# Attention stage: PE transposes of x, a bias product and pairwise row additions replaced by VectorE work; one product of the exp stages issued earlier

### Which function is being tuned?

```python
# attention (layer 1), encoding_bias = adj
q, k = heads(x @ Wq.T), heads(x @ Wk.T)
v = heads(x @ Wv.T + bv)
a = einsum('bnhd,bmhd->bhnm', q, k) * SCALE + adj[:, None]
a = where(all(a == 0, axis=-1)[..., None], -inf, a)
a = nan_to_num(softmax(a, axis=-1))
o = einsum('bhnm,bmhd->bnhd', a, v).reshape(B, N, 384) @ Wo.T + bo
x = _layernorm(x + o)

# exp layers (two of them)
u = u_left * triu(adj) + u_right * triu(adj, 1).T      # u_left = h (h W_left)^T / temper
w = exp(u) * adj
ctx = (w / (w.sum(-1, keepdims=True) + 1e-10)) @ (h @ W_lin.T + b_lin)
h = relu((ctx - mean) / (std(ctx, ddof=1) + 1e-3) * ln_a + ln_b)
```

### What does the change do?

In the attention stage x is loaded in 32-row blocks (four transfers a graph, as the other stages do) and VectorE's block transpose turns it in SBUF; PE's three transposes of x are gone, ScalarE's high part reads SBUF, and the low part moves from VectorE to GpSimd. The bias of v leaves PE and is added by VectorE as v is taken out of its bank, which ScalarE did. VectorE's four operations on three heads become twelve on one head, each with a row sum as a second result, and GpSimd's two pairwise additions and VectorE's reduction of them are gone. Reciprocals and the weights kept are made in two halves of the heads. One small operation on [128, 1] (nmr2) becomes a tensor_scalar. In the exp stages `ahead` (chunk 0 of the next pair) is called before the other products of the odd round and not after them, one of GpSimd's two small operations for the standard deviation is folded into VectorE's, and the other comes before the low part of the weights in odd rounds. Some waits at the stages' hand-overs move.

```diff
+            load_blocks(sp, x[:, sl], src, K, c + 4, S(f"blocks{sl}"))            # attention, sync
-            sp.dma_start(x[:, sl], tile_of(src, K, c + 4)).then_inc(S(f"loaded{sl}"), 16)
...
     def values(pe, K, c):
-        core.bias_product(pe, bV[:, 0:D], 3)
         for kt in range(KT):
             last = mm3(pe, bV[:, 0:D], [t[:, kt] for t in xT_of(c)], [wh[:, 2, kt], wl[:, 2, kt]],
-                       False, kt == KT - 1)
+                       kt == 0, kt == KT - 1)
...
-    def transpose_x(pe, K, c):
-        ...
-        for kt in range(KT):
-            last = pe.transpose(bT[:, kt * N:(kt + 1) * N], x[:, c % U, kt * 128:(kt + 1) * 128], core.ident[:, :])
...
     def scalar(act, K, c):
-        if is_live(K, c - 1):
-            act.wait_ge(S("v_ps"), T("v_ps", K, c - 1))
-            act.activation(v[:, (c - 1) % 2], bV[:, 0:D], ACT.Copy).then_inc(S("v"), 1)
         if is_live(K, c + 3):
-            act.wait_ge(S("xT_ps"), T("xT_ps", K, c + 3))
-            act.activation(xT_of(c + 3)[0], tiles(bT), ACT.Copy).then_inc(S("xT_hi"), 1)
+            act.wait_ge(S("xT32"), T("xT32", K, c + 3))
+            act.wait_ge(S("v_ps"), T("v_ps", K, c - 1))
+            act.activation(xT_of(c + 3)[0], xT32[:, (c + 3) % 2], ACT.Copy).then_inc(S("xT_hi"), 1)
...
     def gpsimd(pool, K, c):
-            pool.wait_ge(S("rkeep"), T("rkeep", K, c - 1))
             for r in range(R):
+                pool.wait_ge(S("rkeep"), T("rkeep", K, c - 1, per=2, extra=-1 if r < 2 else 0))
...
+        if is_live(K, c + 3):
+            pool.wait_ge(S("xT_hi"), T("xT_hi", K, c + 3))
+            pool.tensor_tensor(xT_of(c + 3)[1], xT32[:, (c + 3) % 2], xT_of(c + 3)[0].bitcast(fp32), ALU.subtract)\
+                .then_inc(S("xT_lo"), 1)
...
-            pool.tensor_tensor(half[:, :, :], a[:, :, 0:N // 2], a[:, :, N // 2:N], ALU.add).then_inc(S("half"), 1)
-            pool.wait_ge(S("half"), T("half", K, c))
-            pool.tensor_tensor(quarter[:, :, :], half[:, :, 0:N // 4], half[:, :, N // 4:N // 2], ALU.add).then_inc(S("quarter"), 1)
...
+    def kept_weights(dve, K, c, k):
+        m, heads = hs[:, c % 2], slice(HEADS // 2 * k, HEADS // 2 * (k + 1))
+        dve.wait_ge(S("exp_parts"), T("exp_parts", K, c, per=R, extra=-2 if k == 0 else 0))
+        dve.reciprocal(m[:, RI, heads], m[:, ES, heads]).then_inc(S("rinv"), 1)
+        dve.wait_ge(S("extreme"), T("extreme", K, c))
+        dve.wait_ge(S("rinv"), T("rinv", K, c, per=2, extra=k - 1))
+        dve.scalar_tensor_tensor(m[:, RK, heads], m[:, EX, heads], 0.0, m[:, RI, heads], op0=ALU.not_equal, op1=ALU.mult)\
+            .then_inc(S("rkeep"), 1)
...
     def vector(dve, K, c):
+        if is_live(K, c - 1):
+            dve.wait_ge(S("v_ps"), T("v_ps", K, c - 1))
+            dve.tensor_tensor(v[:, (c - 1) % 2], bV[:, 0:D], bias_v[:, :], ALU.add).then_inc(S("v"), 1)
...
-        if is_live(K, c + 3):
-            dve.wait_ge(S("xT_hi"), T("xT_hi", K, c + 3))
-            dve.tensor_tensor(xT_of(c + 3)[1], tiles(bT), xT_of(c + 3)[0].bitcast(fp32), ALU.subtract)\
-                .then_inc(S("xT_lo"), 1)
...
-                dve.scalar_tensor_tensor(a[:, part], tiles(banks[r]), scale,
-                                         adj[:, c % U].unsqueeze(1).to_broadcast([128, KT, N]),
-                                         op0=ALU.mult, op1=ALU.add).then_inc(S("a_parts"), 1)
+                for ct in range(KT):
+                    i = KT * r + ct
+                    last = dve.scalar_tensor_tensor(a[:, i], banks[r][:, ct * N:(ct + 1) * N], scale, adj[:, c % U],
+                                                    op0=ALU.mult, op1=ALU.add, accum_out=hs[:, c % 2, SUM, i:i + 1])
+                last.then_inc(S("a_parts"), 1)
...
-            dve.wait_ge(S("quarter"), T("quarter", K, c))
-            dve.tensor_reduce(m[:, SUM], quarter[:, :, :], AX.X, ALU.add).then_inc(S("sum"), 1)
+            dve.wait_ge(S("max_parts"), T("max_parts", K, c, per=R))
+            dve.tensor_tensor(hs[:, c % 2, EX], hs[:, c % 2, SUM], hs[:, c % 2, NM], ALU.logical_or).then_inc(S("extreme"), 1)
...
+            kept_weights(dve, K, c, 0)
+        if is_live(K, c + 4):
+            dve.wait_ge(S(f"blocks{c % U}"), B("blocks", K, c + 4, U, 64))
+            dve.wait_ge(S("xT_lo"), T("xT_lo", K, c + 2))
+            dve.transpose(xT32[:, c % 2].rearrange("p a b -> p (a b)"), x[:, c % U]).then_inc(S("xT32"), 1)
         if is_live(K, c - 2):
             dve.wait_ge(S("rstd2"), T("rstd2", K, c - 2))
-            dve.scalar_tensor_tensor(col(c, NMR2), col(c, AG2), -1.0, col(c, RSTD2), op0=ALU.mult,
-                                     op1=ALU.mult).then_inc(S("nmr2"), 1)
+            dve.tensor_scalar(col(c, NMR2), col(c, AG2), col(c, RSTD2), -1.0, ALU.mult, ALU.mult)\
+                .then_inc(S("nmr2"), 1)
+        if is_live(K, c):
+            kept_weights(dve, K, c, 1)
...
     def products(pe, K, c):                                   # exp stages
+        ahead(pe, K, c)
...
-            pool.tensor_tensor(col(c, VE), col(c, AG + 1), core.scalar(UNBIASED), ALU.mult).then_inc(S("var1"), 1)
-            pool.wait_ge(S("var1"), T("var1", K, c - 2))
-            pool.tensor_tensor(col(c, SD), col(c, VE), core.scalar(SQRT), ALU.pow).then_inc(S("sigma"), 1)
+        if c % 2 == 1:
+            deviation(pool, K, c)
+            weights_lo(pool, K, c)
+        else:
+            weights_lo(pool, K, c)
+            deviation(pool, K, c)
...
-    ph.programs = Programs(sync, (context, products, ahead), scalar, gpsimd, vector)
+    ph.programs = Programs(sync, (context, products, nothing), scalar, gpsimd, vector)
```

More of the change, by code:

```diff
@@ L21 @@
 AX = mybir.AxisListType
-SCALARS = [-0.5, 0.5, 1e-12, 1e-5, float(D) / (D - 1)]
-INV_SQRT, SQRT, EPS_INNER, EPS_OUTER, UNBIASED = range(5)
+SCALARS = [-0.5, 0.5, 1e-12, 1e-5]
+INV_SQRT, SQRT, EPS_INNER, EPS_OUTER = range(4)
 LAST = (G - U) // 2
@@ L85, in _ @@
                 setup_sync(core, sp)
+                sp.dma_start(attn.bias_v[:, :], core.bias_in[3].unsqueeze(0).to_broadcast([128, D]))\
+                    .then_inc(core.sem("bias_v"), 16)
                 run(sp, [(s.sync,) for s in stages])
@@ L274 @@
 RINGS = {"d": {"x": ("xT32", 1), "adj": ("delta", 1), "res": ("y", 1)},
-         "a": {"x": ("xT_ps", 1), "adj": ("a_parts", 4), "res": ("y", 1)},
+         "a": {"x": ("xT32", 1), "adj": ("a_parts", 4), "res": ("y", 1)},
          "e": {"x": ("xT32", 1), "adj": ("mask_r", 1), "res": ("y", 1)}}
@@ L370, in o_free, with nothing @@
             eng.wait_ge(self.prev.sem(f"stored{c}"), self.prev.moved("stored", LAST, U - 2 + c, 2, 16))
+def nothing(eng, K, c):
+    pass
 def mm3(pe, out, lhs, rhs, first, last):
@@ L473, in scores_and_turned @@
             pe.wait_ge(*prev.every("h_lo"))
+        if ph.follows("e", K, c, at=1):
             pe.wait_ge(*prev.every("w"))
@@ L780, in context, with ahead, g_hi, h_hi @@
             pe.matmul(bC[c % 2][:, 0:D + 2], el, hh, start=False, stop=True).then_inc(S("ctx"), 1)
+    def ahead(pe, K, c):
+        if isinstance(K, int) and K == 0 and c == -1:
+            core.weights_ready(pe, n)
+        if ph.follows("a", K, c, at=-1):
+            pe.wait_ge(*prev.every("a_parts", per=HEADS // KT))
+        if c % 2 == 1 and is_live(K, c + 1):
+            first_chunk(pe, K, c + 1)
+    def g_hi(act, K, c, j):
+        if is_live(K, c):
+            act.wait_ge(S("u_ps"), T("u_ps", K, c - 1))
+            act.wait_ge(S("g_ps"), P2("g_ps", K, c, per=KT, extra=j - 2))
+            act.activation(chunk(g[0], j), bG[j][:, :], ACT.Copy).then_inc(S("g_hi"), 1)
+    def h_hi(act, K, c):
+        if is_live(K, c):
+            act.wait_ge(S("h_ps"), T("h_ps", K, c))
+            act.activation(h[0][:, c % 2, 0:D], bH[:, 0:D], ACT.Copy).then_inc(S("h_hi"), 1)
     def products(pe, K, c):
+        ahead(pe, K, c)
         if ph.follows("a", K, c, at=1):
@@ L804, in products @@
             last.then_inc(S("u_ps"), 1)
[L806 to L824, removed]
     def scalar(act, K, c):
@@ L857, in scalar, with weights_lo, deviation @@
                            scale=col(c - 3, RSTD2)).then_inc(S("o"), 1)
+    def weights_lo(pool, K, c):
+        if is_live(K, c - 1):
+            pool.wait_ge(S("eT_hi"), T("eT_hi", K, c - 1))
+            pool.tensor_tensor(eTs[1][:, (c - 1) % 2], ea[:, :], eTs[0][:, (c - 1) % 2].bitcast(fp32), ALU.subtract).then_inc(S("eT_lo"), 1)
+    def deviation(pool, K, c):
+        if is_live(K, c - 2):
+            pool.wait_ge(S("agg"), T("agg", K, c - 2))
+            pool.tensor_tensor(col(c, SD), col(c, AG + 1), core.scalar(SQRT), ALU.pow).then_inc(S("sigma"), 1)
     def gpsimd(pool, K, c):
-        core.next_split(pool, core.split_lo, n, K, c)
         if is_live(K, c):
@@ L909, in ctx_moments @@
             dve.wait_ge(S("bn"), T("bn", K, c - 2))
-            dve.tensor_scalar(col(c, RS), bC[c % 2][:, D:D + 1], 1e-10, None, ALU.add).then_inc(S("rsum"), 1)
```

(60 more changed lines are left out.)

### What does the profiler show before the change?

How to read it: one execution, slowest core, us unless ns; L and a number is a source line. 1 busy time by engine, 2 the same in 40 slices (tenths; PEclk the granted TensorE clock), 3 DMA queues, 4 the chain that set the end, 5 groups by cost and what they waited for, 6 DMA issues and landing times.

```text
span 3016.1 us, 75904 instructions
## 1 busy us (share of the span) xinstructions
PE 2891.2 (96%) x21504; PEld 2810.0 (93%) x21504; DVE 2420.2 (80%) x7053; ACT 1664.3 (55%) x4667; POOL 2303.6 (76%) x3265
## 2 busy tenths in 40 slices
PE   8999997999999998899998899998999999999998
PEld 8999997899999998899998898988999999999997
DVE  7999996777777776666666777777888888999998
ACT  5555555888887874444443444444544444555554
POOL 5877775888888887777776888887766666777777
PEclk9999999999999999999999999999999999999999
DMA  5333332222222223333334444443322223333332
GB/s 150 89 94 92 93 96 72 71 62 70 61 69 61 66 64 89 71 77 77 77 76 114 90 102 97 97 101 78 89 66 64 66 65 75 88 92 94 91 93 73
DMA packets 745735, 249.87 MB, mean 83 GB/s; under 512 B 603514, under 2 KB 742932, under 8 KB 745492
## 3 DMA queue, kind: packets, MB, share of 16 engines
q1 hardware_dynamic: 745620, 248.48, 34.0%
HBM read 172.79 MB, written 75.50 MB: 82 GB/s over the span
## 4 chain that ended last, share of the span: by engine, by line
PE 47%; DVE 19%; POOL 16%; issue 11%; ACT 5%; DVEq 1%; DMA 0%; ACTq 0%; POOLq 0%; SPq 0%
PE bank L375 12%; PE bank L376 12%; PE bank L377 12%; POOL xTl_exp L871 3%; PE bank L479 3%; PE bank L173 2%; PE bank L1107 2%; POOL sm_exp L881 2%; POOL t_exp L891 2%; PE bank L1083 1%; PE bank L1149 1%; POOL eTl_exp L875 1%; ACT t_exp L848 1%; DVE sm_first L643 1%; POOL mask_exp L868 1%
## 5 line engine op out<-in xcount | busy, mean ns | idle before, releaser
L376 PE MATMUL bank<-w_lo,xTh_last 128*128 128x384 f32 x1152 | 389.2, 338 | 0.0
L375 PE MATMUL bank<-w_hi,xTh_last 128*128 128x384 f32 x1152 | 387.6, 336 | 0.0
L377 PE MATMUL bank<-w_hi,xTl_last 128*128 128x384 f32 x1152 | 385.7, 335 | 0.0
L1196 ACT ACTIVATE e_attn<-a_attn,hs_attn 128x128 f32<-128x128 f32 x768 | 298.0, 393 | 112.1 <-DVE hs_attn L1284 112.1
L375 PE MATMUL bank<-xTh_exp,w_hi 128*128 128x256 f32 x1152 | 326.5, 283 | 0.2 <-issue 0.2
L376 PE MATMUL bank<-xTl_exp,w_hi 128*128 128x256 f32 x1152 | 326.1, 283 | 0.0
L377 PE MATMUL bank<-xTh_exp,w_lo 128*128 128x256 f32 x1152 | 326.0, 283 | 0.0
L173 PE MATMUL bank<-bias,pick 128*128 128x384 f32 x768 | 277.6, 361 | 3.9 <-ACT eT_attn L1217 1.1
L534 ACT ACTIVATE t_last<-z_last,sm_last 128x384 f32<-128x384 f32 x128 | 90.8, 709 | 282.6 <-DVE sm_last L643 282.6
L556 POOL TENSOR_TENSOR eTl_last<-eT_last,eTh_last 128x256 fp32r<-128x256 f32 x128 | 114.3, 893 | 142.0 <-ACT eTh_last L523 141.9
L375 PEld LDWEIGHTS bank<-xTh_exp,w_hi 128*128 128x128 f32 x1152 | 221.0, 192 | 0.6 <-issue 0.6
(11 more groups left out here) (235 smaller groups left out, 10898.8 us busy)
## 6 DMA issues: line engine op xcount, KB each, us to landing
x<-scratch SPq DMA_DIRECT2D x1024, 48.0 KB, 2.3
scratch<-o SPq DMA_DIRECT2D x192, 192.0 KB, 2.3
res<-scratch SPq DMA_DIRECT2D x192, 192.0 KB, 2.4
adj<-adj SPq DMA_DIRECT2D x384, 64.0 KB, 2.0
scratch<-y SPq DMA_DIRECT2D x128, 192.0 KB, 1.9
x<-x SPq DMA_DIRECT2D x256, 48.0 KB, 2.3
res<-x SPq DMA_DIRECT2D x64, 192.0 KB, 2.4
x<-scratch SPq DMA_DIRECT2D x64, 192.0 KB, 3.0
```

The costliest lines, as they stand in the source:

```text
L375: pe.matmul(out, lhs[0], rhs[0], start=first, stop=False)
L376: pe.matmul(out, lhs[0], rhs[1], start=False, stop=False)
L377: return pe.matmul(out, lhs[1], rhs[0], start=False, stop=last)
L1196: last = act.activation(e[:, c % 2, i], a[:, i], ACT.Exp, bias=hs[:, c % 2, NM, i:i + 1], accum_out=hs[:, c % 2, ES, i:i + 1])
```

### How long did it take before?

| | us |
|---|---|
| median of three runs (lowest, highest) | 3019.62 (3017.64, 3020.18) |
| the profiled execution's own time | 3017.91 |
| its span in the trace | 3016.1 |
| busy: PE / VectorE / GpSimd / ScalarE | 2891.2 / 2420.2 / 2303.6 / 1664.3 |

### What was predicted before the run?

Attention was taken as bound by PE, then by VectorE at 9.9 us a graph; the exp stages by PE's idle waits for late low parts. 3019.6 - 15 - 35 = 2970 us, range 2930 to 3010.

### Faster or slower?

Change in run time: -1.7%.

The kernel after takes 2966.55 us (median of four runs, 2965.01 to 2967.29) against 3018.64 us for the kernel before (now also the median of four runs): a ratio of 0.9826, 95% interval 0.9809 to 0.9843, or 52.1 us less. The forecast was 2970 us.

What follows compares the result with a forecast made beforehand.

Steps and rivals of the forecast that it cites:

- The exp stages were forecast at 35 us: Exp stages: half of PE's idle time, about 70 us in both, was expected back, 35 us.
- the step that named the cause: Exp stages: PE's odd round is shorter than VectorE's work in it; chunk 0 first evens the rounds out; no separate size.
- the forecast's two reasons: Exp stages: chunk 0 first evens out PE's rounds, and an earlier deviation shortens VectorE's waits; together 35 us.
- half of the idle time: Exp stages: the share of PE's idle time expected back, 35 us of about 70.
- The idle time itself: Exp stages: PE idle 12.1 and 15.1 us of 200, put at about 70 us in both.
- In attention the gain was forecast at 15 us: Attention: about 0.24 us a graph times 64, 15 us.
- the limit named: Attention: VectorE decides, at 9.7 us a graph, 9.9 with some waits; PE alone would need about 9.5.
- The mis-sized term: Attention, VectorE: twelve additions with a row sum at about 360 ns replace four of 548, 4.3 us for 2.2.
- VectorE's start: Attention: VectorE's busy time before the change, taken as 7.8 us a graph.
- The danger named: Attention: row-sum operations keep 520 ns from PSUM, VectorE needs 11.6 us a graph, about 3080 us; slower had chance 0.09.

### Why the total was right and its reasons only in part

**The main cause: GpSimd's work on the standard deviation in the exp stages, 36.4 of 52.1 us.** The title doesn't name this part of the change. Before, a loop ran in the first exp stage from GpSimd's low parts and its two small operations on the variance to VectorE, ScalarE, VectorE and ScalarE again, and back to GpSimd, 13.70 us for two graphs. PE had no piece in it; its waits for the chunks' low parts were a consequence. Only the folded operation, put into the kernel before, gave 28.6 us; only the deviation ahead of the weights' low part in odd rounds gave 22.2 us; both together 36.4 us. On GpSimd, one operation is 0.27 us from its start to the next one's, twice a pair. In the first exp stage, with 32 pairs, that makes 17 us, and the folded operation gave 16.7; with both parts the stage gave 17.8, as PE's own work then sets the time (busy 195 us of 200, and the chain of waits from 1300 to 1330 us holds matmuls alone). Most of the rest, 17.5 us, came from the second exp stage, by the same two parts; what loop holds the second stage stays open.

**The exp stages were forecast at 35 us and gave 36.6, but the step that named the cause failed, so the amount is luck.** It said that PE's odd round was too short for VectorE's work in it and that chunk 0 first would even the rounds out. That order alone, in the kernel before, left the time where it was: 3018.34 against 3018.28 us. Beside the new deviation it gave nothing either: from VectorE's first use of the deviation to its last, the exp stages take 887.3 us with it and 887.1 without. Of the forecast's two reasons only the other, that an earlier deviation shortens VectorE's waits, was true, and it carried everything. The amount, half of the idle time, was a guess at a share and not a price from rows. The idle time itself was put too high as well: 12.1 and 15.1 us of 200, over stages of 442.4 and 467.7 us, make 62 us and not 70.

**In attention the gain was forecast at 15 us and measured at 14.3, again by luck, since the limit named was the wrong one.** The forecast had PE's transposes of x (0.48 us) and the bias product (0.17 us) gone, and then VectorE as the limit at 9.9 us a graph. Measured were 9.95 us a graph (40 starts of the layer norm's moments, which VectorE makes once a graph, from 605.3 to 993.4 us), and the last of the stage's 64 starts comes 14.3 us earlier. But VectorE was busy 8.55 of those 9.95 us (85.94 of 100), not 9.7. With its twelve additions put back to four, it had less to do and the kernel took 2966.57 us, the same. What held the stage was the hand-over from PE's weighted values to PE's output product, 1.23 us, in which ScalarE makes the rounded high part of that product's operand and VectorE its low rest. Before, 0.88 us of scores and 0.48 us of transposes on PE covered it; after, the scores alone, and PE waited 0.4 us a graph. Three transposes of nothing useful put back in that place cost 0.0 us. With the weighted values ahead of v's product on PE, so that this product covers the hand-over, and VectorE's low part of the output ahead of its addition of v's bias, the kernel took 2955.83 us, and ScalarE and VectorE then held the stage; with PE's order alone it took 2973.18, as the low part stood behind v's product. So the transposes' 0.48 us bought close to nothing. Between the stage's first and last start 9.4 us were gained, near what the bias product's 0.17 us make of 64 graphs, 11 us, an estimate from the length of one matmul in the chain of waits. The other 4.9 us were gained before the first start. What of that is due to the block loads, and what to the changed order of PE's first rounds, wasn't tried alone.

**The mis-sized term was VectorE's additions.** Twelve at 360 ns for four at 548 was put at 2.1 us more. The price of one was right (285 and 83 ns), but successive instructions overlap. In the trace of the kernel after:

```profile
748.88 0.28 DVE L1293 SCALAR_TENSOR_TENSOR a_attn<-bank,adj 128x128 f32<-128x128 f32 x1
749.09 0.08 DVE L1293 DVE_READ_ACCUMULATOR a_attn<-bank,adj 128x1 f32 x1
749.09 0.29 DVE L1293 SCALAR_TENSOR_TENSOR a_attn<-bank,adj 128x128 f32<-128x128 f32 x1
...
749.63 0.56 DVE L1297 TENSOR_REDUCE hs_attn<-a_attn 128x3 f32<-128x384 f32 x1
750.10 0.28 DVE L1293 SCALAR_TENSOR_TENSOR a_attn<-bank,adj 128x128 f32<-128x128 f32 x1
```

One addition follows another after 0.21 us, and a part of three with its maximum takes 1.22 us (748.88 to 750.10), where the part with one addition took 1.05 us (745.43 to 746.48 in the kernel before). That is about 0.65 us more a graph (4.87 us from the first addition to the operation after the last maximum, for 4.22), not 2.1; with the four additions back, VectorE's busy time fell by 0.36 us a graph. By the Trainium skill, "VectorE: DVE Perf Modes", section "Two Vector instructions with no wait between them", an operation that also writes out its accumulator is two instructions; this trace agrees, with 768 of each kind. A smaller slip went the other way: VectorE's start was put at 7.8 us a graph, but 78.22 us of 100 at 10.14 us a graph are 7.93.

**The danger named did not come.** It needed 520 ns for an addition with a row sum that reads PSUM, as for the one from SBUF; the addition measured 285 ns and its read 83. The 520 ns are a mean of two kinds in the kernel before: 60 of the 128 operations took about 250 ns, and the 68 others over 720. All of these 68 started while GpSimd had an operation running, and none of the 60 did.

### What carries over to other kernels?

An engine that waits is not thereby on the loop that sets the time: follow the chain of waits once round a steady stretch, and if the waiting engine has no piece in it, look first at what is in it. In this kernel's first exp stage, reordering PE gave nothing, while 0.27 us off a small operation inside the loop came back in every round until PE was full. The Trainium skill, "Perfetto Trace Analysis", section "Identifying the Most-Contended Engine", says to optimize the engine with the highest occupancy first; here that was PE (187.9 us of 200, its weight loads 182.1), and its new order gave 0.0 us, while the 36.4 us came from small operations on GpSimd, busy 153.4 us of 200, so in this stage the measurement decides against starting with PE's own work. Before work is taken off a full engine, look at what it covers: if a hand-over to other engines and back lies beneath it, only the part longer than the hand-over is gained. Price a run of short instructions by start to start in the timeline, not by the sum of their means. And before a mean is taken as a price, see whether it is one kind of operation or two.

### What did the hardware show that was not expected?

- A small VectorE operation can last as long as the GpSimd operation beside it. The nmr2 operation on [128, 1] was a scalar_tensor_tensor with both tensors in SBUF before; in 62 of 64 rounds it started 0.07 us after the start of one of GpSimd's normalisations and ended 0.01 to 0.02 us after that one's end (752.80 to 753.57 us, GpSimd's 752.73 to 753.56), 760 ns by its mean. As a tensor_scalar with the same three values it starts 0.07 us after the same GpSimd operation in most rounds (746.33 for 746.26 us) and takes 214 ns. The moment is the same in both traces, which leaves the form; no run changed it alone.
- VectorE's operation that takes the deviation, also a scalar_tensor_tensor on SBUF, shows the same. With the low part of the weights put behind the deviation on GpSimd it runs beside it in odd rounds, and its mean rose from 160 ns to 247, at most 394. With only the operation folded it stayed at 156 ns. With both parts in the kernel before, GpSimd's low part and VectorE's operation end together:

```profile
1310.68 0.46 POOL L862 TENSOR_TENSOR eTl_exp<-ea_exp,eTh_exp 128x128 fp32r<-128x128 f32 x1
1310.81 0.35 DVE L972 SCALAR_TENSOR_TENSOR sm_exp<-sm_exp 128x1 f32<-128x1 f32 x1 [1.49 <-POOL sm_exp L867]
```
